# Weight sums of a Strassen-form expert layer, stored one by one instead of four together

**Profiler page.** One profiled execution on the slowest core, in us unless ns is written; L12 is line 12 of the kernel. 1 busy time (PEld: TensorE's weight loads), 2 busy tenths in 40 slices (PEclk: granted clock), 3 DMA queues, 4 the chain that ended last, 5 costly groups with the idle time before them and its releaser, 6 DMA issues.

```text
span 2604.7 us, 56067 instructions
## 1 busy us (share of the span) xinstructions
PE 2549.8 (98%) x17912; PEld 2396.1 (92%) x17912; DVE 1975.7 (76%) x3235; ACT 1538.1 (59%) x2892; POOL 316.2 (12%) x388
## 2 busy tenths in 40 slices
PE   6999999999999999999999999999999999999998
PEld 4899999999999999999999999999999999999998
DVE  5888888888888888888778888877888874544555
ACT  3566566666666665666666666666666654443454
POOL 3333323332333322000000000000000000000000
PEclk9999999999999999999999999999999999999999
DMA  6877777777777776555555555555555564433454
GB/s 221 271 246 257 253 265 264 239 253 265 260 256 259 252 257 232 208 198 198 189 193 191 200 207 200 187 191 195 199 206 204 184 206 132 124 121 121 145 173 149
DMA packets 270442, 545.08 MB, mean 209 GB/s; under 512 B 66096, under 2 KB 71344, under 8 KB 270256
## 3 DMA queue, kind: packets, MB, share of 16 engines
q1 hardware_dynamic: 251808, 476.98, 54.8%
q0 software_dynamic: 18432, 67.12, 7.2%
q10 hardware_dynamic: 144, 0.28, 0.0%
HBM read 472.95 MB, written 71.30 MB: 209 GB/s over the span
## 4 chain that ended last, share of the span: by engine, by line
PE 90%; DVE 4%; issue 2%; ACT 1%; DMA 1%; SPq 1%; DVEq 0%; ACTq 0%
PE y_ps L581 9%; PE y_ps L583 9%; PE y_ps L582 9%; PE up_ps L581 7%; PE up_ps L583 7%; PE up_ps L582 7%; PE gate_ps L582 6%; PE gate_ps L581 6%; PE gate_ps L583 6%; PE pair_ps L581 6%; PE pair_ps L583 6%; PE pair_ps L582 6%; PE o_ps L581 2%; PE o_ps L583 2%; PE o_ps L582 2%
## 5 line engine op out<-in xcount | busy, mean ns | idle before, releaser
L1148 DVE TENSOR_TENSOR w_lo<-w_raw,w_hi 128x1792 fp32r<-128x1792 f32 (+1 forms) x281 | 514.0, 1829 | 156.0 <-ACT w_hi L821 151.9
L821 ACT ACTIVATE w_hi<-w_raw 128x1792 fp32r<-128x1792 f32 (+1 forms) x281 | 428.6, 1525 | 41.2 <-DMA w_bias<-we_dram 40.8
L581 PE MATMUL y_ps<-hid_hi,d_hi 128*128 128x512 f32 (+2 forms) x1120 | 423.5, 378 | 6.6 <-DVE hid_lo L1148 6.5
L583 PE MATMUL y_ps<-hid_hi,d_lo 128*128 128x512 f32 (+2 forms) x1120 | 421.0, 376 | 0.0
L582 PE MATMUL y_ps<-hid_lo,d_hi 128*128 128x512 f32 (+2 forms) x1120 | 420.5, 375 | 0.0
L581 PE MATMUL up_ps<-x_hi,w_hi 128*128 128x256 f32 (+2 forms) x1328 | 383.9, 289 | 15.6 <-DVE x_lo L1148 12.5
L583 PE MATMUL up_ps<-x_hi,w_lo 128*128 128x256 f32 (+2 forms) x1328 | 382.9, 288 | 0.0
L582 PE MATMUL up_ps<-x_lo,w_hi 128*128 128x256 f32 (+2 forms) x1328 | 382.6, 288 | 0.0
L581 PE MATMUL gate_ps<-x_hi,w_hi 128*128 128x256 f32 (+2 forms) x1120 | 325.3, 290 | 0.8 <-DVE gate L1405 0.8
L582 PE MATMUL gate_ps<-x_lo,w_hi 128*128 128x256 f32 (+2 forms) x1120 | 324.4, 290 | 0.0
L583 PE MATMUL gate_ps<-x_hi,w_lo 128*128 128x256 f32 (+2 forms) x1120 | 324.1, 289 | 0.0
(11 more groups left out here) (209 smaller groups left out, 6060.5 us busy)
## 6 DMA issues: line engine op xcount, KB each, us to landing
w_raw<-we_dram SPq DMA_DIRECT2D x433, 256.0 KB, 2.9
w_raw<-sums SPq DMA_DIRECT2D x208, 512.0 KB, 3.7
w_raw<-we_dram SPq DMA_DIRECT2D x208, 384.0 KB, 4.2
x_raw<-xt_dram SPq DMA_DIRECT2D x132, 256.5 KB
made<-we_dram POOLq DMA_DIRECT2D x64, 512.0 KB, 5.5
sums<-made POOLq DMA_DIRECT2D x64, 512.0 KB, 6.4
out<-late SPq DMA_DIRECT2D x128, 256.0 KB, 2.4
w_hi<-layer SPq DMA_DIRECT2D x105, 256.0 KB, 4.2
```

What stands on the lines that cost most here:

```text
L581: nc.tensor.matmul(ps, left_hi, right_hi, start=start, stop=False, skip_group_check=more)
L583: return nc.tensor.matmul(ps, left_lo, right_hi, start=False, stop=stop, skip_group_check=more)
L821: nc.scalar.activation(out, raw, ACT.Copy).then_inc(done, 1)
L1148: nc.vector.tensor_tensor(out, raw, hi, ALU.subtract).then_inc(done, 1)
```

**Timings so far.**

| what | value |
|---|---|
| median of three executions | 2606.38 us (2604.74 to 2610.28) |
| the profiled execution | 2606.53 us, span 2604.7 us |
| TensorE busy | 2549.8 us (98%) |
| VectorE busy | 1975.7 us (76%) |
| ScalarE busy | 1538.1 us (59%) |
| GpSimd busy | 316.2 us (12%), all in the first 16 of 40 slices |
| granted TensorE clock | 9 tenths or more in every slice |
| share of the chain that ended last | TensorE 90%, VectorE 4% |
| DMA | 545.08 MB, of which the software queue 67.12 MB in 18432 packets |

**Reference program.**

```python
expert = jnp.argmax(opcode_onehot, axis=-1)
up = jnp.einsum('bsd,bhd->bsh', x, wu) + bu[:, None, :]
gate = jnp.einsum('bsd,bhd->bsh', x, wg) + bg[:, None, :]
hidden = jax.nn.silu(up) * gate
out = jnp.einsum('bsh,bdh->bsd', hidden, wd) + bd[:, None, :]
...
x = x + _L0_cond_ref(...)
x = x + _L1_cond_ref(...)   # x W_base + b_base + 2 * sum_e w_e (x As_e) Bs_e
```

**Modification.** Each of the four sums gets its own store to its quarter of the row of `sums`, issued as soon as the sum is made. For the first expert (`e` = 0) the next sum follows at once. From the second expert on, GpSimd waits after each of the first three stores until it has landed, and then makes the next sum; the next slice's load waits for the fourth. The semaphore of a slice is counted in steps of 64 instead of 16.

```diff
             def sums_of(e):
 
-                count = sp.snap(16 * e + 16)
+                count = sp.snap(64 * e + 64)
                 sp.compute_val(count)
                 return count
...
                 if n:
-                    pool.wait_ge(s_out[(n - 1) % NJ], 16 * ((n - 1) // NJ + 1))
+                    pool.wait_ge(s_out[(n - 1) % NJ], 64 * ((n - 1) // NJ + 1))
...
+                def leave(k):
+                    pool.dma_start(sums[e, j, :, k * QW:(k + 1) * QW], made[:, k, :]).then_inc(s_out[j], 16)
+
+                def left(count):
+                    if e:
+                        pool.wait_ge(s_out[j], 64 * e + 16 * count)
+
                 nc.gpsimd.tensor_tensor(s3, a11, a21, ALU.subtract).then_inc(s1_ok, 1)
                 pool.wait_ge(s1_ok, 2 * n + 1)
+                leave(0)
+                left(1)
                 nc.gpsimd.tensor_tensor(a21, a21, a22, ALU.add).then_inc(s1_ok, 1)
                 pool.wait_ge(s1_ok, 2 * n + 2)
+                leave(3)
+                left(2)
                 nc.gpsimd.tensor_tensor(a11, a21, a11, ALU.subtract).then_inc(s2_ok, 1)
                 pool.wait_ge(s2_ok, n + 1)
+                leave(1)
+                left(3)
                 nc.gpsimd.tensor_tensor(a12, a12, a11, ALU.subtract).then_inc(s4_ok, 1)
                 pool.wait_ge(s4_ok, n + 1)
-                pool.dma_start(sums[e, j], made[:, 0:4, :].rearrange("p k q -> p (k q)")).then_inc(s_out[j], 16)
+                leave(2)
```

**Outcome.** Change in run time: -0.16%.

The changed kernel takes 2601.22 us (median of 14 runs, 2595.74 to 2605.11) against 2605.37 us for the kernel before (14 runs, 2595.73 to 2610.28): ratio 0.9984, 95% interval 0.9976 to 0.9992. That is about 4 us less, 2 to 6 us by the interval.

The account below looks back on a forecast made before the run. The prediction took TensorE to bound the kernel, with no load waiting for sums and no cost from issues or packets; about 3 us of TensorE's 6.5 us of waits for VectorE returned, giving 2603 us, between 2596 and 2612.

Parts of the forecast that it names:

- TensorE bounds the kernel and GpSimd is off the path: Where the change acts, TensorE is busy 197.2 of 200 us; GpSimd must only stay ahead of loads, but can slow VectorE.
- GpSimd's new pace, about 24 us a slice and an end near 1470 us: GpSimd's slices from the second expert: 10.3 us kept, three 0.58 us issues, four store waits of about 12 us together.
- No load waits for the sums: Loads reading sums back: a 16-batch expert fills four tiles, 313 us, while its successor's sums take 192, so no wait.
- the rival: Small first expert, two tiles before the second: some 70 us stall, about 2676 us; strongest way to slower (slower overall 0.20).
- The spread gives back half of 6.5 us, about 3 us, less than the whole loss in either case: TensorE's two largest waits for VectorE, 100 to 1140 us, 3.9 and 2.6 us: spaced sums give half back.
- The extra issues and small packets cost nothing on the path: GpSimd's three added issues of 0.58 us per slice and the 1 KB packets were taken to cost nothing on the path.

**Why the prediction was right, and where its sizes were off.**

The forecast was 2603 us, between 2596 and 2612, most likely within 0.2%; the kernel takes 2601.22 us against 2605.37, ratio 0.9984 (0.9976 to 0.9992).

**The main cause.** GpSimd's sums hold VectorE. A VectorE tensor_tensor with its operands in SBUF that starts while a sum runs takes 0.85 to 0.96 us instead of 0.42, and in the kernel before up to three in a row are held, since four sums follow one another. With a pause after each sum VectorE loses 0.17 to 0.20 us per sum instead of 0.26 to 0.27, in lumps of 0.4 to 0.6 us instead of 1.05, which its lead over TensorE mostly absorbs. A kernel with the same small stores at the same pace, but the four sums bunched, took 2612.85 us, where the changed kernel took 2601.22 and 2598.81 us in its two comparisons: the pauses are worth 12 to 14 us. About 8 us of that is spent again by the four separate stores: with sums bunched and four stores without waits the kernel took 2613.21 against 2605.05 us. Half of these 8 us is seen in the trace: the DRAIN with which GpSimd closes the program takes 6.61 us after 256 stores and 2.52 us after 64. What is left is the measured 4 to 7 us.

**TensorE bounds the kernel and GpSimd is off the path.** Right, but the step took VectorE's loss too lightly. With GpSimd's sums left out after the first expert and its transfers kept, the kernel took 2584.38 us, 21 us less, though DMA was denser (share 0.82 against 0.76 from 300 to 500 us). The Trainium skill, SBUF — State Buffer, section Who interferes with whom, says that a VectorE instruction with two SBUF inputs contends with a GpSimd instruction that reads SBUF, and that the order of issue decides which of the two blocks. The traces agree on both orders: VectorE 0.96 instead of 0.42 us behind a sum, and a sum 1.71 instead of 0.73 us behind VectorE's 2.02 us `w_lo` operation, which makes the low parts of the weights. The same section says that ScalarE never waits on anyone; the traces agree, as its `w_hi` operation took 1691 ns on average with the sums and 1692 ns without.

**GpSimd's new pace, about 24 us a slice and an end near 1470 us.** Right: 24.5 us and 1502.8 us, by 3.1 us for each wait where 2.9 was taken. It didn't matter in itself: bunched sums at about 16 us a slice (2613.21 us) and at the slow pace (2612.85 us) took the same time.

**No load waits for the sums.** Right. None of SyncE's waits names a store of the sums, so the rival, a small first expert with a stall of some 70 us, didn't occur. Its price was also wrong by the prediction's own rows: with two tiles ahead of the second expert, 232 us is where the third tile asks for its first slice; its last is asked for at 304 us (trace of before) and was stored from 323 us on in the changed kernel, which leaves about nothing after 20 us of lead. A stall of 70 us or more needs a first expert of one tile.

**The spread gives back half of 6.5 us, about 3 us, less than the whole loss in either case.** The direction and mechanism were right; this term was mis-sized. The pauses give 12 to 14 us. The bound was taken from TensorE's two largest waits in one trace, and that row is a poor gauge: two executions of the unchanged kernel showed 12.2 and 3.8 us of waits in all, while leaving the sums out saves 21 us.

**The extra issues and small packets cost nothing on the path.** This step failed. With the sums bunched, four stores in place of one cost 8 us. 4.1 us of it lies behind the last matmul, where nothing hides it: GpSimd's closing DRAIN grows from 2.52 to 6.61 us. So an engine's time can count where TensorE doesn't wait for it, once TensorE has finished. How the other 4 us arise stays open: VectorE isn't stretched during an issue alone (0.00 us on average over some 70 operations that start in one, changed kernel), and no run here separates the issues from the transfers. Packets of 1 KB don't appear in the profile either. The profile pages of the kernel before and the changed kernel read:

```profile
DMA packets 270442, 545.08 MB, mean 209 GB/s; under 512 B 66096, under 2 KB 71344, under 8 KB 270256
DMA packets 273517, 545.11 MB, mean 210 GB/s; under 512 B 69169, under 2 KB 74417, under 8 KB 273329
```

All the further packets are under 512 B, and the 5248 between 512 B and 2 KB are the same as before. The software queue, which carries GpSimd's DMAs, counts 3072 more, 16 for each of the 192 further stores.

The forecast took 3 us of gain and no cost; measured were 12 to 14 us of gain and 8 us of cost. The two errors, 9 to 11 us too little gain and 8 us too little cost, cancel almost wholly. That the total came so near is luck; that pauses help, and why, was foreseen.

**What to carry to other kernels.**

An engine off the path can still cost time through the engine beside it: look at the mean duration of the same VectorE operation in stretches with and without GpSimd work (508 against 419 ns here), not only at who waits for whom. If GpSimd's tensor work can't be moved, put a pause after each operation, with a real dependency such as a landed store, and keep an operation from standing directly behind the issue of a DMA on the same engine: that order alone cost 29 us here (2642.47 against 2613.21 us). Before splitting a store to get those pauses, price the split alone; here it took back more than half of what the pauses gave. Look also behind the last matmul: 192 further DMAs issued by GpSimd, the last of them over 1000 us before the end, added 4.1 us to its closing DRAIN (2.52 us for 128 DMAs, 6.61 us for 320), about 21 ns each. Pauses made without splitting the store should keep these 4.1 us; no run here tried that.

**What the runs showed of the hardware that was not expected.**

The first is the hold behind an issue. With a sum queued directly behind the issue of a store, VectorE is held already during the issue. In the kernel with four stores and no waits, 38 of the VectorE operations between 300 and 900 us that started in an issue and reached over the next sum and into the next issue were stretched by 0.88 us on average and 1.06 us at most; behind a sum alone no kernel shows more than 0.59 us. Where the issue has no sum directly behind it, operations that start in it are not stretched: 0.01 us at most over 42 of them in that same kernel, and over some 70 in the changed one. A sum takes 0.75 us there, so a hold of up to 1.06 us begins before the sum's recorded start. That it begins when the sum is queued is my reading; the runs show the durations and that the order alone (2642.47 against 2613.21 us) makes the difference.

The second is the closing DRAIN of GpSimd, 2.52 us in the three traces with 128 DMAs by GpSimd and 6.61 us in the five with 320. Leaving the sums out didn't change it. The bytes are the same in both groups (67.1 MB) and the packets of that queue rise by a sixth only (18432 to 21504), so what fits is the number of DMAs, 2.5 times as many. The last of these DMAs lies over 1000 us before the end in every trace. It ends 0.2 us before the span does, so it counts in full.
